# Two more PSUM banks for the last FFN outputs, and two results placed later in VectorE's queue

## What was changed

Outputs 8 and 9 go to `p_S` and `p_T` in place of `p_A1` and `p_D`. Their waits for results 6 and 7 become waits for the last reading of those banks by the graph layer and the transposes. On VectorE, `result(6)` moves behind `best_logits(4)` and `hidden_low(5)`, directly ahead of `result(7)`.

```diff
-        p_Y = [p_A1, p_D]
+        p_Y = [p_A1, p_D] * (PAIRS - 1) + [p_S, p_T]
...
-                if i >= 2:
+                if 2 <= i < TILES - 2:
                     pe.wait_ge(out_done, i - 1)
+                if i == TILES - 2:
+                    pe.wait_ge(neigh_read, TILES)
+                if i == TILES - 1:
+                    pe.wait_ge(xT_lo_done, TILES)
...
-                products(p_Y[u][0:ROWS, :], [(lambda k: hid_hi[:, v, k, tok], lambda k: w2_hi[:, k, :]),
+                products(p_Y[i][0:ROWS, :], [(lambda k: hid_hi[:, v, k, tok], lambda k: w2_hi[:, k, :]),
...
-                stt(s_all[:, i, :], p_Y[u][0:ROWS, :], gate_s[:, u, :], x_all[:, i, :], ALU.mult, ALU.add).then_inc(out_done, 1)
+                stt(s_all[:, i, :], p_Y[i][0:ROWS, :], gate_s[:, u, :], x_all[:, i, :], ALU.mult, ALU.add).then_inc(out_done, 1)
...
             gates(PAIRS - 2)
-            result(TILES - 4)
             best_logits(PAIRS - 1)
             hidden_low(PAIRS)
+            result(TILES - 4)
             result(TILES - 3)
             normalise(PAIRS - 1)
```

## The computation

```python
x = x + gnn(layernorm(x), edges, ...)          # graph layer
n = layernorm(x)
logits = n @ router_w.T                         # 64 experts
probs, idx = top_k(softmax(logits), 2)
pos = position of each choice among the earlier choices of its expert
keep = pos < 512
y = gelu(n @ w1.T + b1) @ w2.T + b2
x = x + y * sum(where(keep, probs, 0))          # the gate
```

## Baseline

| what | us |
|---|---|
| three runs | 181.01, 181.00, 181.78 |
| median | 181.01 |
| profiled execution | 181.31 |
| span of the profile | 179.5 |
| TensorE (PE) busy | 167.3 (93%) |
| VectorE (DVE) busy | 147.6 (82%) |
| ScalarE (ACT) busy | 88.0 (49%) |
| GpSimd (POOL) busy | 61.7 (34%) |

### One profiled run, no edit

How to read it: one execution, slowest core, us unless ns; L and a number is a source line. 1 busy time by engine, 2 the same in 40 slices (tenths; PEclk the granted TensorE clock), 3 DMA queues, 4 the chain that set the end, 5 groups by cost and what they waited for, 6 DMA issues and landing times.

```text
span 179.5 us, 3363 instructions
## 1 busy us (share of the span) xinstructions
PE 167.3 (93%) x1184; PEld 119.5 (67%) x1184; DVE 147.6 (82%) x366; ACT 88.0 (49%) x176; POOL 61.7 (34%) x99
## 2 busy tenths in 40 slices
PE   5999899999999999999999998999999999979960
PEld 3666577777777776765766667776867676847830
DVE  3689899999998989699667848975897789988882
ACT  3682466657546565532013433831774186585800
POOL 6491447836538270390014231111211130440000
PEclk9999999999999999999999999999999999999995
DMA  5967992264685565775100000000100110203033
GB/s 145 318 235 147 356 320 61 54 124 86 113 167 125 101 111 97 147 143 96 54 0 0 4 0 0 0 4 0 59 0 4 57 59 0 61 20 96 20 98 114
DMA packets 21564, 16.13 MB, mean 90 GB/s; under 512 B 15383, under 2 KB 16145, under 8 KB 21546
## 3 DMA queue, kind: packets, MB, share of 16 engines
q1 hardware_dynamic: 21342, 15.66, 35.2%
q0 software_dynamic: 96, 0.23, 0.4%
q10 hardware_dynamic: 108, 0.01, 0.0%
HBM read 10.02 MB, written 5.86 MB: 89 GB/s over the span
## 4 chain that ended last, share of the span: by engine, by line
PE 61%; DVE 18%; POOL 8%; ACT 5%; issue 5%; DVEq 1%; POOLq 0%; ACTq 0%
PE p_A L615 7%; PE p_A L556 5%; PE p_S L592 4%; PE p_S L596 4%; PE p_S L593 4%; PE p_G L592 4%; PE p_G L596 4%; PE p_G L593 4%; POOL rstd L385 3%; DVE wn_raw L840 3%; PE p_G L715 3%; PE p_S L715 2%; PE p_G L716 2%; PE p_S L716 2%; ACT wn_hi L486 2%
## 5 line engine op out<-in xcount | busy, mean ns | idle before, releaser
L384 POOL TENSOR_SCALAR ve<-squares 125x1 f32<-125x1 f32 x20 | 5.2, 260 | 60.7 <-ACT wn_hi L486 42.4
L929 DVE TENSOR_TENSOR hot_row<-places,key_col 128x960 f16<-128x960 f16 (+1 forms) x28 | 20.7, 738 | 3.8 <-PE p_A L615 3.8
L715 PE MATMUL p_G<-g_hi,adj 125*125 125x512 f16 x50 | 19.1, 381 | 0.0
L715 PE MATMUL p_S<-g_hi,adj 125*125 125x512 f16 x50 | 19.0, 380 | 0.0
L716 PE MATMUL p_G<-g_lo,adj 125*125 125x512 f16 x50 | 18.9, 379 | 0.0
L716 PE MATMUL p_S<-g_lo,adj 125*125 125x512 f16 x50 | 18.9, 379 | 0.0
L929 DVE TENSOR_TENSOR hot_col<-places,key_col 128x1008 f16<-128x1008 f16 (+1 forms) x28 | 18.6, 663 | 0.0
L486 ACT ACTIVATE wn_hi<-wn_raw,neg_mean 125x512 f32<-125x512 f32 x10 | 7.2, 720 | 22.8 <-DVE neg_mean L837 22.8
L372 POOL TENSOR_TENSOR x_all<-x_all,bet 125x512 f32<-125x512 f32 x10 | 15.5, 1560 | 8.3 <-DVE hot_col L929 8.3
L615 PEld LDWEIGHTS p_A<-hot_col,hot_row 128*120 128x120 f16 x220 | 14.6, 133 | 2.3
L458 ACT ACTIVATE s_all<-p_S 125x512 f32<-125x512 f32 x10 | 6.0, 597 | 19.8 <-PE p_S L597 18.9
(11 more groups left out here) (178 smaller groups left out, 432.8 us busy)
## 6 DMA issues: line engine op xcount, KB each, us to landing
counts<-count_stage SPq DMA_DIRECT2D x27, 117.2 KB, 4.3
adj<-counts SPq DMA_DIRECT2D x10, 312.5 KB, 4.7
x_all<-in_x SPq DMA_DIRECT2D x10, 256.0 KB, 6.9
result<-s_all SPq DMA_DIRECT2D x10, 224.0 KB
wn_raw<-in_w_neigh_t SPq DMA_DIRECT2D x4, 256.0 KB, 4.5
ws_raw<-in_w_self_t SPq DMA_DIRECT2D x4, 256.0 KB, 5.8
w_raw<-in_w_t SPq DMA_DIRECT2D x2, 512.0 KB, 7.7
result<-s_all SPq DMA_DIRECT2D x10, 26.0 KB
```

Of the source, the lines that this page charges most:

```text
L715: pe.matmul(p_N[i % 2][0:ROWS, :], adj[:, b, src_tile], g_hi[:, b, :], start=(b == 0), stop=False)
L929: ins = dve.tensor_tensor(hot[:, q, 0:chunks, :].rearrange("p c (r t) -> p c r t", t=2), places[:, 0:n].rearrange("p (r t) -> p r t", t=2) ...
```

## Forecast, written ahead of the run

VectorE was taken to bound the kernel where the change acts. Banks zero and result 6's move 0.65 us gave 181.01 + 0.65 = 181.65 us, 0.36% slower, range 181.2 to 182.0 us.

## Timing with the edit

New time over old: 1.0037, so close to no change.

The changed kernel takes 181.78 us (20 runs, 181.31 to 182.21) against 181.00 us (20 runs, 180.62 to 181.78) before. The ratio is 1.0037, 95% interval 1.0027 to 1.0047, so the change costs 0.67 us (0.0037 x 181.0, with 0.49 to 0.85 us as the interval). The two medians differ by 0.78 us. In the two profiled executions the span went from 179.5 to 180.0 us. Only result 6 has another place in VectorE's queue; result 7 keeps its place and comes later behind it.

A forecast was written before the change was run, and what follows sets the result against it.

The forecast's parts named there:

- The logits were not held back: VectorE, ahead of the largest logits: result 6 fills a wait for TensorE, so the reduction still starts near 169.29.
- The cost of the move: VectorE ahead of the softmax's reciprocal: result 6 delays it from 170.70 to about 171.35; about 0.65 us reaches the end.
- The two later stores: Stores at the kernel's end: issued before 173, they still leave well ahead of the last ones.
- The banks: TensorE, output 8: separate banks let it start before result 6 is read, removing a wait with slack behind; zero.
- The rival, logits done earlier than their modelled end: Last logits on TensorE: really done 0.2 to 0.6 us earlier, move costs nothing, time stays 181.0 us; no separate chance.

## Afterwards

### Why the prediction was right

**Main cause: VectorE lost work that filled a wait, and got it back on the path.** Result 6 is the operation on VectorE that multiplies output 6 by its gate and adds `x`. The change moved it from ahead of the largest logits, a reduction that waits for TensorE's logits, to behind the low half of the GELU outputs. The kernel took 181.78 us instead of 181.00, ratio 1.0037 [1.0027, 1.0047]; 0.4% slower was forecast, as 181.65 us (its sum, 181.01 + 0.65, makes 181.66) in a range of 181.2 to 182.0. With result 6 cut to one of its 512 columns the kernel before kept its time (0.9993 [0.9971, 1.0015]), and the changed kernel came back to the time of before (1.0002 [0.9978, 1.0026]). So the same operation had been free in its old place and cost about its length in the new one: the reciprocal of the softmax started 0.59 us later.

**The logits were not held back: right.** The prediction read from two rows that the last logits product ended, by its modelled end, at 169.20, and the reduction began at 169.29, so that nothing was to be won there. In the changed kernel VectorE is idle ahead of the reduction for 0.73 us, and the reduction starts at 169.24: 0.05 us were won, which the prediction had put at nothing. The Trainium skill, "Perfetto Trace Analysis", section "Tensor Engine Instruction (MATMUL, LD_WEIGHTS)", says that the profiler estimates the ends of matmuls, and that VectorE's queue is strictly first in, first out. The trace agrees with the second: result 6 had its gate at 168.5 and its output at 162.7, and still stood behind the reduction in a queue that did nothing. On the first, in each of the six traces in which VectorE stood waiting for the last logits product, it started 0.04 us after that product's modelled end; no run here shows how far the modelled ends are off elsewhere.

**The cost of the move: right, 0.65 us forecast, 0.58 to 0.67 measured.** The prediction had one more result ahead of the reciprocal, with nothing left to hide it. One result takes 0.66 to 0.67 us of the queue. Before, the reciprocal of the softmax at 170.70 came 0.03 us after ScalarE's last sum; after, at 171.29, with ScalarE no earlier. All behind it is a chain: largest probabilities, choice, positions, gates, results. The last pair's first result, result 8, moved from 174.78 to 175.36. The trace's 0.58 and 0.59 us are less than one result because the two results began at 169.97, where result 7 alone had begun at 170.01, and the reciprocal had followed 0.69 us behind result 7, not 0.66. They and the ratio's 0.67 lie inside the ratio's interval of 0.49 to 0.85 us; that the forecast lies within 0.02 of the ratio is closer than the runs can tell. The two later stores were right as well: tiles 6 and 7 were issued between 170.74 and 171.93, the last ones from 176.14 on.

**The banks: right with the old order, zero.** The prediction saw slack behind TensorE's wait for result 6. With the two new banks alone the ratio is 0.9988 [0.9968, 1.0007]. TensorE started output 8 at 169.03 instead of 169.52 and then waited 1.24 us instead of 0.77 for VectorE's choice.

**The rival, logits done earlier than their modelled end: fell.** With only one column of result 6 ahead of it, the reduction could have started near 168.8, and it waited until 169.28. The prediction did not name a second reason why the old place was free. ScalarE's exponentials started at 169.96 in the kernel before, though the negated largest logits were done at 169.77: they came 0.01 us behind a table load on ScalarE (an instruction that occupied it from 168.67 to 169.95), and in all eight traces they follow that load by 0.01 to 0.02 us. By these times even an earlier reduction would have brought the reciprocal forward by no more than 0.03 us, to the end of ScalarE's last sum at 170.67.

**What the prediction did not see.** The banks don't help the old order, but they give the new order slack that it lacks without them. With the old banks and result 6 moved, output 8 had to wait for result 6: TensorE stood idle for 1.66 us and output 9 ended 0.01 us ahead of the positions, where the changed kernel waits 1.82 us between the two. The ratio was 1.0064 [1.0036, 1.0093]. That interval overlaps the changed kernel's, so the gain shows in the single executions: five of 12 took 183.2 to 183.5 us, while none of 20 of the changed kernel took more than 182.21. In a further one that was traced, of 183.18 us, TensorE's granted clock fell to 0.50 over outputs 8 and 9, and the positions came 1.5 us later for it. That the other five were the same is not shown; their mean clock (0.982 to 0.983, and 0.982 in the traced one) agrees with it. What makes the clock fall in one execution and not in another stays open: with the gap filled by idle products one of seven was still long (182.93 us), and two of 36 executions of the kernel before, whose gap ahead of output 8 was 0.31 us in its trace, took 183.1 us.

### What to carry to other kernels

An operation that fills a wait is free where it stands. Before moving it away, compare when the next operation's other input is ready, here the logits at 169.2, with when the queue gets to it: if the two coincide, the move only opens a hole, and the operation is paid again at its new place. A chain that names an operation doesn't show that shortening it helps, because a second chain of equal length can end at the same point; cutting the operation to one column in either place answers this in two runs.

### What the runs showed of the hardware

TensorE's granted clock can fall behind a gap of 1.66 us in one execution and not in another of the same kernel. Behind such a gap, which followed a long busy stretch, it went to 0.50, the 1.2 GHz level, over 172 to 174 us, and 512-column products followed each other every 0.43 us instead of 0.215; in another execution the same gap left it at 1.00. The Trainium skill, "TensorE: Matmul & The Clock Gate", Part 1, section "HAM oscillation — how this bites in real kernels", tells of waits, longer ones than this gap, that throttle the engine again so that the next products start slow. The trace agrees only in part: after the gap the first products still ran at full clock (0.24 and 0.22 us apart), and the clock fell only when work had begun again. That the gap was the cause is not shown here.
